# Paged attention on eight cores: cached positions gathered straight from the input, replaced positions gathered over them

### What does this kernel compute?

```python
def reference(x, ...):
    x = x + L0(x, cond0)      # einsum('bct,bcd->bdt', x, weights[cond0])
    x = x + L1(x, cond1)      # x @ W_base.T + low-rank adapter cond1, passed through Wt and Wp, scaled
    x = x + L2(x, block_tables, kv_lens)
    x = x + L3(x, cond2)      # x @ W.T + low-rank adapter cond2, scaled
    return x

# L2, paged attention: H, G, HD = 8, 4, 64; BLOCK = 16; WINDOW = 256; x is (64, 64, 512)
        pos = kv_lens[:, None] + jnp.arange(Tx, dtype=jnp.int32)
        q = _rope(q, pos)
        k = _rope(k, pos)
        slot = pos // BLOCK
        off = pos % BLOCK
        blk = jnp.take_along_axis(block_tables, slot, axis=1)
        k_blocks = k_blocks.at[blk, :, off, :].set(k.transpose(0, 2, 1, 3))
        v_blocks = v_blocks.at[blk, :, off, :].set(v.transpose(0, 2, 1, 3))
        k_all = k_blocks[block_tables].transpose(0, 2, 1, 3, 4).reshape(Bx, G, -1, HD)
        v_all = v_blocks[block_tables].transpose(0, 2, 1, 3, 4).reshape(Bx, G, -1, HD)
        ...
        allowed = (kpos[None, None, :] <= pos[:, :, None]) & (kpos[None, None, :] > pos[:, :, None] - WINDOW)
        scores = jnp.where(allowed[:, None, None, :, :], scores, -jnp.inf)
        p = jax.nn.softmax(scores, axis=-1)
        o = jnp.einsum('bghts,bgsd->bghtd', p, v_all).reshape(Bx, H, Tx, HD)
        ...
```

### Which lines change?

The cache blocks are not copied to DRAM any more. The scratch `blocks` is zeroed by four plain stores. Own and listed keys and values are scattered into it as before. Each attention row is now gathered twice into one of five buffers: `from_cache` gathers all its positions from the input, and `replace`, which waits for the first to land, gathers from the scratch, over the same buffer. The indices of the second gather lie out of bounds, and are skipped, for positions that nobody writes. VectorE and TensorE work out which positions are written (`matches`, `kept`, `row_indices`, six and three small matmuls); TensorE waits for the result ahead of the own keys. The scatters of own and listed keys move from the end of the projection into the start of attention, between the first cache gathers.

```diff
-UNITS = 8
-FETCH = 2
+HELD = 5
+CLEARS = 4
...
+    first_row = nc.alloc_sbuf_tensor_at("attn_kvt0", [CP, CHUNKS, 2, G, HD], F32, offset=first_row_byte)
+    a["kvt"] = [first_row] + [tile(f"kvt{i}", [CP, CHUNKS, 2, G, HD]) for i in range(1, HELD)]
...
+def scatter_own(pool, m, dram, sem):
+
+    for p in range(GP):
+        pool.wait_ge(sem("keys_turned"), p + 1)
+        pool.wait_ge(sem("keys_squared"), p + 1)
+        scatter_kv(pool, dram, m["own_dest"][:, p:p + 1], m["kv_own"][:, p], sem(f"own_scattered{p}"))
+
+
+def scatter_listed(pool, m, dram, sem, p):
+
+    pool.wait_ge(sem("keys_turned"), GP + p + 1)
+    pool.wait_ge(sem("keys_squared"), GP + p + 1)
+    scatter_kv(pool, dram, m["listed_idx"][p][:, 1:2], m["kv_listed"][:, p], sem(f"listed_scattered{p}"))
+
+
+def scatters_landed(pool, sem):
+
+    for p in range(GP):
+        pool.wait_ge(sem(f"own_scattered{p}"), 16)
+        pool.wait_ge(sem(f"listed_scattered{p}"), 16)
...
-            go(v.tensor_scalar(m["row_idx"][:].rearrange("p c b -> p (c b)"), spread_ps, float(BLOCK),
-                               col(C_IN_BLOCK, slice(0, CP)), ALU.mult, ALU.add))
+            go(v.tensor_scalar(m["row_at"][:], spread_ps, float(BLOCK), col(C_IN_BLOCK, slice(0, CP)), ALU.mult, ALU.add))
             done("masks")
+
+        def matches():
+
+            go(v.tensor_scalar(m["matches"][:], m["dist"][:, :, 0:READS], READS - 0.5, None, ALU.is_lt))
+            go(v.tensor_scalar(m["in_block"][:], iota[0:CP, 0:BLOCK], col(C_IN_BLOCK, slice(0, CP)), None, ALU.is_equal))
+            go(v.tensor_tensor(m["kept_of"][:, OWN * BLOCK:].rearrange("p (g r) -> p g r", g=2),
+                               rmask[0:HALF_READS].unsqueeze(1).broadcast_to([HALF_READS, 2, GP]),
+                               rblk[:].unsqueeze(2).broadcast_to([HALF_READS, 2, GP]), ALU.mult))
+            done("matches")
+
+        def kept():
+
+            dve.wait_ge(sem("written_mm"), 1)
+            link(v.tensor_scalar(m["kept"][:].rearrange("p g o -> p (g o)"), written_ps, 0.5, SKIP, ALU.is_lt, ALU.mult))
+            for g in range(2):
+                go(v.tensor_tensor(m["kept_of"][:, GP * BLOCK * g:GP * BLOCK * (g + 1)].rearrange("p (r o) -> p r o", r=GP),
+                                   rmask[0:HALF_READS].unsqueeze(2).broadcast_to([HALF_READS, GP, BLOCK]),
+                                   m["kept"][:, g, :].unsqueeze(1).broadcast_to([HALF_READS, GP, BLOCK]), ALU.mult))
+            done("kept_of")
+
+        def row_indices():
+
+            dve.wait_ge(sem("kept_mm"), 1)
+            pieces = kept_ps.rearrange("p (c x) -> p c x", c=CHUNKS)
+            for c in range(CHUNKS):
+                go(v.tensor_tensor(m["kept_at"][:, OWN * c:OWN * (c + 1), :],
+                                   pieces[:, c, 0:OWN * BLOCK].rearrange("p (b o) -> p b o", o=BLOCK),
+                                   m["in_block"][:].unsqueeze(1).broadcast_to([CP, OWN, BLOCK]), ALU.mult))
+            go(v.tensor_scalar(m["cache_idx"][:], pieces[:, :, OWN * BLOCK:], float(BLOCK), col(C_IN_BLOCK, slice(0, CP)),
+                               ALU.mult, ALU.add))
+            done("cache_idx")
+            link(v.tensor_reduce(m["far"][:], m["kept_at"][:], AX.X, ALU.add))
+            link(v.tensor_tensor(m["row_idx"][:].rearrange("p c b -> p (c b)"), m["row_at"][:], m["far"][:], ALU.add), "row_idx")
...
+        matches()
         rows_out(1)
         weight_blocks(3, sem("cw_in3"))
+        kept()
         own_rest(0)
         dve.wait_ge(sem("rows_padded"), 16 * GP)
         split_low(1, "wkvl")
...
         own_rest(1)
         scales()
         rows_out(3)
-        for o in range(2, KC):
...
+        own_rest(2)
+        row_indices()
+        own_rest(3)
...
-        def store(u):
-            sp.wait_ge(sem(f"blocks_in{u % FETCH}"), stored(u))
-            sp.dma_start(unit(u), m[f"fetch{u % FETCH}"][:]).then_inc(sem(f"blocks_out{u % FETCH}"), 16)
+        def clear(i):
+            rows = dram["blocks"].rearrange("(i p r) (o f) -> i p (r o) f", i=CLEARS, p=HALF_READS, o=OQ)[i]
+            sp.dma_start(rows, m["zeros"][:].unsqueeze(1).broadcast_to([HALF_READS, rows.shape[1], KV]))\
+                .then_inc(sem("blocks_cleared"), 16)
...
-        for u in range(FETCH):
-            store(u)
+        sp.wait_ge(sem("zeros_made"), 1)
+        clear(0)
         load(m["pcol"][:], "pcol", "pcol_in")
         sp.wait_ge(sem("raw_out"), 2)
         sp.wait_ge(sem("raw_high"), 1)
         load(m["raw"][:], "wqt", "raw_in")
-        for u in range(FETCH, 2 * FETCH):
-            store(u)
+        clear(1)
         sp.wait_ge(sem("rows_padded"), 16 * GP)
         for i in range(2):
             sp.wait_ge(sem(f"scattered{i}"), 16 * GP * ROUNDS // 2)
...
         sp.wait_ge(sem("raw_out"), 3)
         sp.wait_ge(sem("raw_high"), 2)
         load(m["raw"][:], "w3t", "w3_in")
-        for u in range(2 * FETCH, UNITS):
-            store(u)
+        for i in range(2, CLEARS):
+            clear(i)
+        sp.wait_ge(step, marks["row_idx"])
         load(m["wo"][:], "wot", "wo_in")
...
-        def fetch(u):
-            at = u % FETCH
-            if u >= FETCH:
-                pool.wait_ge(sem(f"blocks_out{at}"), stored(u) - 16)
-            pool.indirect_dma_start(m[f"fetch{at}"][:], None, t["kv_rows"],
-                                    bass.IndirectOffsetOnAxis(ap=m["cache_idx"][:, u // 4, u % 4:u % 4 + 1], axis=0),
-                                    bounds_check=NCACHE * 4 - 1, oob_is_err=False).then_inc(sem(f"blocks_in{at}"), 16)
...
-        for u in range(3 * FETCH, UNITS):
-            fetch(u)
-        for at in range(FETCH):
-            pool.wait_ge(sem(f"blocks_out{at}"), 16 * UNITS // FETCH)
-        for p in range(GP):
-            pool.wait_ge(keys["turned"], p + 1)
-            pool.wait_ge(keys["squared"], p + 1)
-            scatter_kv(pool, dram, m["own_dest"][:, p:p + 1], m["kv_own"][:, p], sem(f"own_scattered{p}"))
-        for p in range(GP):
-            pool.wait_ge(keys["turned"], GP + p + 1)
-            pool.wait_ge(keys["squared"], GP + p + 1)
-            scatter_kv(pool, dram, m["listed_idx"][p][:, 1:2], m["kv_listed"][:, p], sem(f"listed_scattered{p}"))
-        for p in range(GP):
-            pool.wait_ge(sem(f"own_scattered{p}"), 16)
-            pool.wait_ge(sem(f"listed_scattered{p}"), 16)
+        pool.wait_ge(step, marks["row_idx"])
+        pool.wait_ge(sem("blocks_cleared"), 16 * CLEARS)
...
+        def written():
+
+            pe.wait_ge(step, marks["matches"])
+            for g in range(2):
+                for j in range(WH):
+                    mm = pe.matmul(written_ps[:, BLOCK * g:BLOCK * (g + 1)], m["matches"][:, j, HALF_READS * g:HALF_READS * (g + 1)],
+                                   m["valid"][:, j, :], start=(j == 0), stop=(j == WH - 1))
+            mm.then_inc(sem("written_mm"), 1)
+
+        def kept():
+
+            pe.wait_ge(step, marks["kept_of"])
+            width = OWN * BLOCK + OWN
+            for c in range(CHUNKS):
+                mm = pe.matmul(kept_ps[:, width * c:width * (c + 1)], m["spread"][:, CP * c:CP * (c + 1)], m["kept_of"][:],
+                               start=True, stop=True)
+            mm.then_inc(sem("kept_mm"), 1)
...
         pe.wait_ge(sem("pb_low"), 1)
+        written()
...
+            if o == 1:
+                kept()
...
+        pe.wait_ge(step, marks["row_idx"])
         for p in range(2):
             own_keys(p)
...
-        act.wait_ge(sem("blocks_out0"), 16 * UNITS // FETCH)
...
-        by_position = dram["blocks"].rearrange("r (o f) -> (r o) f", o=OQ)
-        for row in range(OWN):
-
-            wait(pool, values_mm, 2 * (row - QUAD) + 2)
-            if 1 < row < QUAD:
-                pool.wait_ge(scores_mm, 2 * row - 3)
+        cached = t["kv_rows"].rearrange("r (o f) -> (r o) f", o=OQ)
+        replaced = dram["blocks"].rearrange("r (o f) -> (r o) f", o=OQ)
+
+        def gather(row, rows, idx, count):
             for c in range(CHUNKS):
-                pool.indirect_dma_start(kvt[row % QUAD][0:CP, c].rearrange("p k g d -> p (k g d)"), None,
-                                        by_position,
-                                        bass.IndirectOffsetOnAxis(ap=s["row_idx"][:, c, row:row + 1], axis=0),
-                                        bounds_check=READS * BLOCK - 1, oob_is_err=False)\
-                    .then_inc(kv_in[row % QUAD], 16)
+                pool.indirect_dma_start(kvt[row % HELD][0:CP, c].rearrange("p k g d -> p (k g d)"), None, rows,
+                                        bass.IndirectOffsetOnAxis(ap=s[idx][:, c, row:row + 1], axis=0),
+                                        bounds_check=count - 1, oob_is_err=False).then_inc(kv_in[row % HELD], 16)
+
+        def from_cache(row):
+            wait(pool, values_mm, 2 * (row - HELD) + 2)
+            gather(row, cached, "cache_idx", NCACHE * BLOCK)
+
+        def replace(row):
```

(88 more changed lines are left out.)

8 lines of the change are left out of this document (1 added, 7 removed).

### Where does the old version spend its time?

How to read it: one execution, slowest core, us unless ns; L and a number is a source line. 1 busy time by engine, 2 the same in 40 slices (tenths; PEclk the granted TensorE clock), 3 DMA queues, 4 the chain that set the end, 5 groups by cost and what they waited for, 6 DMA issues and landing times.

```text
span 245.6 us, 3630 instructions; the slowest of 8 cores (232.4 to 245.6 us)
## 1 busy us (share of the span) xinstructions
PE 198.9 (81%) x1249; PEld 147.8 (60%) x1249; DVE 145.5 (59%) x453; ACT 91.7 (37%) x213; POOL 82.2 (33%) x85
## 2 busy tenths in 40 slices
PE   0669969599899526898999909796896999999884
PEld 0454736255577315677888706674784688678672
DVE  4983695817415911568559574879689269455020
ACT  3110604124337310324133554665555366542310
POOL 2604267256747502800414274514414040000000
PEclk9999997889999955999999995999999799999999
DMA  7998969996895299968542045723214130010101
GB/s 174 290 306 280 328 189 284 250 307 146 236 246 190 71 238 324 203 167 270 177 169 85 13 137 121 205 75 112 77 40 112 44 91 27 0 45 0 43 4 51
DMA packets 11164, 37.62 MB, mean 153 GB/s; under 512 B 3181, under 2 KB 4033, under 8 KB 8260
## 3 DMA queue, kind: packets, MB, share of 16 engines
q0 software_dynamic: 6128, 19.04, 29.5%
q1 hardware_dynamic: 4770, 17.96, 23.2%
q10 hardware_dynamic: 242, 0.32, 0.4%
HBM read 28.11 MB, written 13.93 MB: 171 GB/s over the span
## 4 chain that ended last, share of the span: by engine, by line
PE 49%; DVE 16%; DMA 16%; issue 10%; ACT 4%; another core or an unknown queue 2%; POOL 1%; SPq 0%; POOLq 0%; DVEq 0%
PE bank L297 10%; PE bank L1382 5%; PE bank L901 5%; DMA xn<-listed 5%; PE bank L1369 5%; DMA listed<-stage,list_idx 4%; DMA fetch<-in_kv_rows,cache_idx 4%; PE bank L1334 3%; PE bank L1321 3%; PE bank L1403 3%; PE bank L855 3%; DMA attn_kvt<-blocks,row_idx 2%; PE bank L892 2%; PE bank L1407 2%; PE bank L872 2%
## 5 line engine op out<-in xcount | busy, mean ns | idle before, releaser
L1309 POOL DMA_INDIRECT attn_kvt<-blocks,row_idx x24 | 25.2, 1048 | 38.4 <-PE bank L1369 26.1
L1491 ACT ACTIVATE attn_prob<-attn_prob,attn_low 128x336 f32<-128x336 f32 x32 | 18.2, 569 | 22.4 <-DVE attn_low L1589 18.5
L794 POOL DMA_INDIRECT listed<-stage,list_idx x16 | 18.6, 1162 | 15.7 <-DVE stage L592 12.2
L1589 DVE CUSTOM_DVE_ANT_0 attn_prob<-bank,attn_mask 128x336 f32<-128x336 f32 x32 | 14.9, 504 | 14.5 <-PE bank L1334 14.0
L892 PE MATMUL bank<-xg,blocks 32*128 32x512 f32 x128 | 16.3, 649 | 3.5 <-DVE stage L590 3.5
L1382 PE MATMUL bank<-attn_ot,wo 128*128 128x128 f32 x128 | 15.7, 277 | 1.5 <-issue 1.0
L1321 PE MATMUL bank<-ident,attn_prob 128*112 128x128 f32 x96 | 16.8, 285 | 0.0
L1345 PE MATMUL bank<-ident,attn_kvt 112*128 112x112 f32 x48 | 8.5, 295 | 9.7 <-DMA attn_kvt<-blocks,row_idx 7.3
L1382 PEld LDWEIGHTS bank<-attn_ot,wo 128*128 128x128 f32 x128 | 14.8, 192 | 2.3 <-issue 2.3
L1369 PE MATMUL bank<-attn_pt,attn_kvt 112*64 112x128 f32 x192 | 14.6, 289 | 0.4 <-ACT attn_pt L1480 0.3
L892 PEld LDWEIGHTS bank<-xg,blocks 32*128 32x128 f32 x128 | 7.1, 205 | 11.3 <-issue 11.0
(11 more groups left out here) (274 smaller groups left out, 498.5 us busy)
## 6 DMA issues: line engine op xcount, KB each, us to landing
blocks<-fetch SPq DMA_DIRECT2D x8, 672.0 KB
xn<-listed SPq DMA_DIRECT2D x4, 258.0 KB, 12.2
wt<-in_wt SPq DMA_DIRECT2D x1, 1024.0 KB
x_own<-in_x_rows SPq DMA_DIRECT2D x1, 1024.0 KB, 12.9
wpt<-in_wpt SPq DMA_DIRECT2D x1, 1024.0 KB, 16.0
raw<-in_wbt SPq DMA_DIRECT2D x1, 1024.0 KB
raw<-in_wkvt SPq DMA_DIRECT2D x1, 1024.0 KB
raw<-in_wqt SPq DMA_DIRECT2D x1, 1024.0 KB
```

What stands on the lines that cost most here:

```text
L794: pool.indirect_dma_start(dram["listed"], bass.IndirectOffsetOnAxis(ap=m["list_idx"][:, n:n + 1], axis=0), m["stage"][:, n % STAGED, :], None,
L1309: pool.indirect_dma_start(kvt[row % QUAD][0:CP, c].rearrange("p k g d -> p (k g d)"), None, by_position, bass.IndirectOffsetOnAxis(ap=s["r ...
L1491: sc.activation(p, p, ACT.Exp, bias=low[:, b % 2, g:g + 1], scale=-1.0, accum_out=rsum[:, b % 2, g:g + 1]).then_inc(exped, 1)
L1589: v.tensor_tensor_reduce(prob[b % 2][:, g, :], s_ps[g % 2][:, 0:NPOS], mask[b % 2][:], 1.0, 3e38, ALU.add, ALU.min, low[:, b % 2, g:g + 1] ...
```

### How fast was the old version?

| what | value |
|---|---|
| time, median of 3 runs | 246.08 us (245.11 to 247.55) |
| profiled execution | 247.4 us; span of its slowest core (core 3) 245.6 us |
| spans of the 8 cores | 232.4 to 245.6 us |
| TensorE busy | 198.9 us (81%) |
| VectorE, ScalarE, GpSimd busy | 145.5, 91.7, 82.2 us |
| moved by DMA | 37.62 MB in 11164 packets |
| chain that ended last | PE 49%, DVE 16%, DMA 16%, issue 10% |

### What was predicted before the run?

It took a chain from mixed rows through DRAM back to TensorE to bound the first 95 us, then TensorE itself, nearly full. Sum: 246.1 - 7 (early gain) + 1.5 (row 2), about 240.5 us, range 235 to 247.5.

### Faster or slower?

The kernel now needs 5.0% more time.

The kernel after takes 258.8 us (median of 4 runs, 256.6 to 259.7), the kernel before 246.0 us: a ratio of 1.050, with a 95% interval of 1.041 to 1.059. It is slower. The profiled execution took 259.5 us. In some executions of any kernel one die runs at a lower granted clock and takes longer; the ratios with an interval leave these out, and where no interval is given too few others were left.

A forecast was written before the change was run, and what follows sets the result against it.

The forecast's parts named there:

- The listed rows would come back earlier, 7 us by 95 us: Before 95 us: without the copies on shared queues, last scatter lands 3 us earlier, load 5 us shorter; say 7 us gained.
- The index lists of VectorE: Ahead of the own keys: TensorE waits for some eight small VectorE links, up to 2.5 us, mostly hidden in remaining wait.
- This gain would be kept to the end, TensorE being nearly full from 95 us on: From about 95 us on: TensorE itself nearly full, so the sum took the early 7 us off the whole time.
- Attention would cost 1.5 us more, at row 2 alone: Attention: row 2's replacement queues 3 us behind row 3's cache gather, lands perhaps 1.5 us sooner; most other rows have time.
- The rival named for the other side: Attention: replacement gathers cost as much as full ones, TensorE stands 3 us at several rows; about 251 us; chance of slower 0.12.

### Why was the prediction wrong?

**The main cause.** Each row of attention gets three more indirect transfers from GpSimd, and that costs 16 us on the slowest core. With the second gathers of rows 1 to 7 left out and all else kept, the kernel took 242.9 us instead of 258.8 us, and so came out 3 us under the kernel before. Two things go with these transfers. On every core GpSimd needs 10.4 to 12 us for a row, where the issues of one gather took 3.5 to 4.1 us, since it issues three transfers, waits for them to land (3.1 to 4.7 us on the slowest core) and issues three more; without the second gathers the less troubled die gained 3.9 us. On one die alone results of TensorE reach ScalarE, VectorE and GpSimd late at the end of runs of six transfers, issued with nothing waited for in between: these engines stood 2 to 5.6 us each time, at five of the six runs in attention. That die gained 14.4 us, and the slowest core is on it. When GpSimd waited for each row's second gather to land, these waits went, except at the one run of six that was left, but the slower pace cost more than they had: 261.7 us. So how the 16 us divide between the pace and the late results was not measured. When every index was in bounds, or the first gathers read neighbouring rows, the waits stayed, at 256.5 and 257.3 us.

**The listed rows would come back earlier, 7 us by 95 us: right on the slowest core.** TensorE's transposes of them began at 83.7 us, without a wait for the load, and the last at 88.4 us; before, they had waited 9.8 us for it, up to 94.2 us. The load was issued 3.1 us earlier (78.9 us instead of 82.0), as forecast, and took 5.3 us instead of 12.2 us. The index lists of VectorE cost TensorE 0.3 us of waiting ahead of the own keys, not 2.5 us. The other cores gained unevenly: the last transposes began 12.1 us earlier on the slowest core, 6.3 to 12.4 us on the others of its die, and 1.6 to 8.0 us on the other die. With one gather a row, from the zeroed scratch alone, the kernel took 237.0 us: the 7 us and more were there to be had.

**This gain would be kept to the end, TensorE being nearly full from 95 us on: wrong.** The first gathers of rows 0 to 2 were put between the scatters of own and listed keys, which made a run of fifteen transfers in 20 us (103.9 to 124.4 us on core 3). ScalarE had to take the third set of listed keys. TensorE had finished it at about 116.5 us, VectorE had read the set before at 118.4 us, and ScalarE began at 127.3 us. Of some 10 us of gain 3.3 us were left when attention began, at 143.7 us instead of 147.0 us. Without those gathers attention began between 131 and 135 us on that die.

**Attention would cost 1.5 us more, at row 2 alone: this term of the sum failed.** It measured 14.2 us on the slowest core (65.3 us from the first to the last transposes of row data before, 79.5 us after) and 3.0 us on core 5 of the other die. The prediction counted issues and landings of one row, and held that GpSimd had time for the others. It had, by and large: for the data of rows 1 to 7 TensorE waited 3.3 us on the slowest core, at row 2, where it had waited 1.4 us before; that is 1.9 us more, near the 1.5 us forecast. What the sum lacked was that ScalarE and VectorE get TensorE's results late there, and what follows from it: TensorE stood idle for 8.7 us more in these rows, and its matmuls, at a granted clock of 0.85 instead of 0.93, took 5.6 us more.

The prediction had GpSimd wait for the first gather of a row before it issues the second. On that the Trainium skill, page "DMA: Bandwidth & Descriptors", section "Two DMAs through the same engine are not ordered", says: the engine that issues a dependent transfer has to wait for the first one's semaphore, and one queue for both is no substitute. No run here left this wait out. What it took shows in the trace: 14.1 us of GpSimd's time in four such waits on the slowest core.

**The rival named for the other side** had TensorE standing 3 us at several rows behind the second gathers, and 251 us. Its premise, that skipped rows save little, was borne out by the 256.5 us with none skipped. Direction and place were near and the time 8 us short; the way was another, since ScalarE and VectorE stood for TensorE's results, and not TensorE for its rows.

**The trace of before held the warning.** On the slowest core it had such waits behind a row of ten indirect transfers (four scatters, two fetches, four scatters, 56.8 to 70.7 us), and one more behind a row of six (96.9 to 104.3 us). The timeline of core 3, before, and then a line of its chain of waits (start us, us, what):

```profile
69.70 0.97 POOL L794 DMA_INDIRECT listed<-stage,list_idx  x1 [0.27 <-issue]
70.97 1.08 ACT L1035 COPY stage<-bank 128x512 f32<-128x512 f32 x2 [6.00 <-remote]
72.50 1.29 DVE L590 COPY stage<-bank 128x512 f32<-128x512 f32 x2 [6.12 <-remote]
...
102.09 3.62 another core or an unknown queue
```

TensorE had work of its own meanwhile, but the first two did not come free: TensorE had finished the mixed rows at 68.1 us, the last four scatters of the list waited for these copies and began at 74.7 us, and the load of the list came behind them. On core 5, without such waits, the same four began at 70.3 us. The third stood in the chain itself. So part of what the slowest core gained early may be these waits going, and not the copies' bytes; the runs do not separate the two. The prediction made nothing of these rows, though waits without a known releaser deserve a question. Only cores 1 and 3 had them before, and these two were the slowest, at 244.7 and 245.6 us beside 232 to 241 us.

**What stays open.** By what path indirect transfers hold back TensorE's results, and why on one die, was not found. The ends of matmuls in a trace are modelled, so it can't be told either whether the signal is late or the matmul. Shown is only that it follows the runs of issues in time, on cores 0 to 3 of at least two chips and on cores 4 to 7 of another. Whether it is the issuing in a row or the number of transfers under way was not separated. A run of six is neither enough nor needed: the two first rows of the kernel before were issued as one, with no such wait, cores 0 and 2 had none behind runs of ten and fourteen, and with one gather a row, from the scratch, ScalarE on core 3 took a result 1.7 us late (at 71.7 us, finished at 70.0) beside a run of four scatters. A version that keeps both gathers and breaks the runs without costing pace was not tried.

### What carries over to other kernels?

A second indirect gather over the first is not cheap because most of its indices are skipped: it costs its issues, about 1 us each, and the wait for the first to land, and here it made longer runs of issues, beside which other engines on one die got TensorE's results late. Look at the spans of all cores, and at waits whose releaser the trace can't name: they may tell of a cost that grows when the same traffic moves to a stage where every result is waited for. Take a copy away and measure that alone before another transfer takes its place; here the removal was worth 9 us, and what came instead cost 22 us.

### What did the runs show of the hardware?

- On one die of the chip, runs of indirect transfers from GpSimd go with late results of TensorE. In the kernel after, ScalarE or VectorE of core 3 stood 2 to 5.6 us at each of five runs of six in attention and 9.6 us at a run of fifteen; no core of the other die had such a wait in the same execution, at the same runs. They were seen on cores 0 to 3 in at least two chips, on cores 4 to 7 in another.
- The length of such a run does not set the wait alone: with gathers in bunches, core 5 waited 2.5 us at a bunch of six and not at all at one of nine.
- A gather that skips most of its rows took GpSimd 1.01 us to issue, the same gather with every index in bounds 1.03 us; the kernel with full second gathers took 256.5 us, the one with skipped ones 258.8 us.
- With TensorE idle for 15.8 us of 79.8 us instead of 7.2 us of 65.5 us in the rows of attention, its granted clock there was 0.85 instead of 0.93, and the same 468 matmuls took 64.0 us instead of 58.3 us.
